# Finer steps, earlier loads and a fourth expert table in a two-layer kernel on one core

**Profiler page.** How to read it: one execution, slowest core, us unless ns; L and a number is a source line. 1 busy time by engine, 2 the same in 40 slices (tenths; PEclk the granted TensorE clock), 3 DMA queues, 4 the chain that set the end, 5 groups by cost and what they waited for, 6 DMA issues and landing times.

```text
span 568.4 us, 11153 instructions
## 1 busy us (share of the span) xinstructions
PE 463.6 (82%) x3502; PEld 349.1 (61%) x3502; DVE 388.7 (68%) x1123; ACT 311.6 (55%) x779; POOL 335.7 (59%) x451
## 2 busy tenths in 40 slices
PE   4788989999999799888998899787996778607773
PEld 2465757677676667566785767565784556506662
DVE  3377797988796878789797886877764363423333
ACT  2445375576668375646547675645676456404453
POOL 2005537458558476787578787663776565643555
PEclk9788999999999999998899999885797898857887
DMA  8332352634553635352552646288564553236421
GB/s 239 107 94 65 107 121 78 146 116 111 144 141 94 185 69 153 65 159 67 151 161 67 187 116 153 73 206 210 151 156 128 166 169 122 103 122 177 134 97 42
DMA packets 61354, 73.21 MB, mean 129 GB/s; under 512 B 17293, under 2 KB 48206, under 8 KB 61296
## 3 DMA queue, kind: packets, MB, share of 16 engines
q1 hardware_dynamic: 50624, 46.12, 29.4%
q0 software_dynamic: 8848, 25.44, 17.1%
q10 hardware_dynamic: 1824, 0.93, 0.6%
HBM read 44.19 MB, written 19.22 MB: 112 GB/s over the span
## 4 chain that ended last, share of the span: by engine, by line
PE 29%; DVE 21%; POOL 14%; issue 13%; ACT 8%; DMA 8%; SPq 4%; another core or an unknown queue 3%; POOLq 0%; ACTq 0%; DVEq 0%
DVE kq_in L559 5%; PE bank L1252 4%; DMA y<-in_hidden 4%; PE bank L518 3%; POOL sorted_rows L1037 2%; ACT rows L970 2%; PE bank L605 2%; PE bank L536 2%; PE bank L1229 2%; DVE y L941 2%; POOL rstd L962 2%; ACT os L1286 2%; DVE gt L609 2%; DMA front<-in_hidden_t 1%
## 5 line engine op out<-in xcount | busy, mean ns | idle before, releaser
L1291 POOL DMA_INDIRECT out<-os,xs_token x71 | 70.3, 990 | 53.0 <-ACT os L1286 21.0
L1037 POOL DMA_INDIRECT sorted_rows<-rows,index x64 | 72.8, 1138 | 27.5 <-POOL index L1033 13.6
L559 DVE SCALAR_TENSOR_TENSOR kq_in<-shared,conv_w,kq_in 128x256 f32<-128x256 f32 x144 | 72.9, 562 | 9.9 <-ACT kq_in L553 9.7
L518 PE MATMUL bank<-front 128*64 128x256 f32 x512 | 65.0, 407 | 12.4 <-DMA bias_t<-in_bias_t 7.3
L1252 PE MATMUL bank<-shared,front 128*128 x220 | 64.4, 445 | 10.7 <-ACT rs L1271 9.7
L605 PE MATMUL bank<-front 128*128 128x256 f32 x256 | 60.8, 384 | 1.1 <-ACT shared L524 1.1
L1252 PEld LDWEIGHTS bank<-shared,front 128*128 128x128 f32 x220 | 47.1, 225 | 20.7 <-issue 13.4
L518 PEld LDWEIGHTS bank<-front 128*64 128x64 f32 x512 | 37.8, 146 | 34.3 <-issue 8.3
L605 PEld LDWEIGHTS bank<-front 128*128 128x128 f32 x256 | 47.0, 191 | 9.3 <-ACT shared L524 2.0
L970 ACT ACTIVATE rows<-y,rstd 128x256 f32<-128x256 f32 x64 | 33.2, 590 | 19.3 <-POOL rstd L964 13.5
L1256 DVE BATCH_NORM_STATS2 st<-bank 128x6 f32<-128x256 f32 x55 | 21.0, 422 | 27.7 <-issue 10.5
(11 more groups left out here) (213 smaller groups left out, 1226.0 us busy)
## 6 DMA issues: line engine op xcount, KB each, us to landing
front<-sorted_rows SPq DMA_DIRECT2D x71, 130.0 KB
front<-in_hidden_t SPq DMA_DIRECT2D x16, 512.0 KB
decay<-gate_clear SPq DMA_DIRECT2D x16, 512.0 KB
y<-in_hidden POOLq DMA_DIRECT2D x16, 512.0 KB
q<-kq_in SPq DMA_DIRECT2D x64, 64.0 KB
carry<-carry_rows SPq DMA_DIRECT2D x32, 128.0 KB, 2.8
hq<-hq SPq DMA_DIRECT2D x64, 64.0 KB
shared<-in_w_expert SPq DMA_DIRECT2D x2, 1024.0 KB
```

Of the source, the lines that this page charges most:

```text
L518: ins = pe.matmul(halves[half(side), kind, :, :], w[:, k, kind * D:(kind + 1) * D], pairs[:, k, side, :, :], start=k == 0, stop=k == KH - 1)
L559: dve.scalar_tensor_tensor(dst, raw[g][:, kind, :, tap:tap + P], conv_w[:, kind, tap:tap + 1], dst, ALU.mult, ALU.add))
L1037: pool.indirect_dma_start(sorted_rows[:, :], bass.IndirectOffsetOnAxis(index[i2][:, b:b + 1], 0), R[:, b, :], None, bounds_check=NE * REGI ...
L1291: pool.indirect_dma_start(out[:, :], bass.IndirectOffsetOnAxis(xs_token[t % LOADS][:, i:i + 1], 0), os_[o][:, i, :], None, bounds_check=TO ...
```

**Starting point.**

| | before |
|---|---|
| median of 3 runs | 572.22 us |
| profiled execution | 569.64 us |
| its span | 568.4 us |
| PE busy | 463.6 us (82%) |
| DVE busy | 388.7 us (68%) |
| POOL busy | 335.7 us (59%) |
| ACT busy | 311.6 us (55%) |
| mean granted TensorE clock | 0.902 |

**Task.**

```python
# hidden: 16 sequences x 512 tokens x 256, float32
k, v, q = (causal_dwconv(hidden @ W.T) for W in (Wk, Wv, Wq))          # D = 64
alpha, eta, theta = gates(hidden)                                       # sigmoid, sigmoid, softplus
for c0 in range(0, S, 128):                                             # 4 chunks, state carried along
    g = clipped_grad_of_mem_loss(W_state, k[:, sl], v[:, sl])           # two 64x64 matrices per sequence
    S, W = scan over tokens:  S = eta*S - theta*g;  W = (1-alpha)*W + S
    out = W2_t @ silu(W1_t @ q)                                         # with the weights of each token
x = layernorm(hidden + rmsnorm(out @ Wo.T) * norm_g * (hidden @ gW.T + gb))
chosen = argmax(x @ gate_w.T)                                           # 8 experts, one for each token
x = layernorm(x + x + expert_w[chosen] @ x)
```

**Change tried.** Five things at once: `yield` is put between the parts of a step that belong to different engines, and the expert layer is split in five generators, one for each stage; the first three weight loads have a semaphore each, and the second x block is issued ahead of the state loads; one Tanh is executed ahead of the first use; the eight padding rows are read by one multiple register load without bounds check; a table of 4 tiles after 15 units stands between those of 14 and 16 units, which leaves 20 tiles to the last. ORDER is new: 2,375 steps in place of 1,029.

```diff
-TABLES = ((12, 40), (14, 8), (NC * G, NT - 48))
+TABLES = ((12, 40), (14, 8), (15, 4), (NC * G, NT - 52))
...
+        first_tanh = sb("first_tanh", [P, 1])
...
-        s_proj, s_load, s_expert = sem("s_proj"), sem("s_load"), sem("s_expert")
+        s_kv, s_qu, s_ae, s_proj, s_load, s_expert = (sem(name) for name in ("s_kv", "s_qu", "s_ae", "s_proj", "s_load", "s_expert"))
...
-            (s_proj, w_kv[:, :, :], halves("w_kv")),
-            (s_proj, w_qu[:, :, :], halves("w_qu")),
-            (s_proj, w_ae[:, :, :], halves("w_ae")),
+            (s_kv, w_kv[:, :, :], halves("w_kv")),
+            (s_qu, w_qu[:, :, :], halves("w_qu")),
+            (s_ae, w_ae[:, :, :], halves("w_ae")),
...
-            (nc.sync if s is s_proj and j % 2 else nc.scalar).dma_start(dst, src).then_inc(s, 16)
+            (nc.sync if s is not s_load and j % 2 else nc.scalar).dma_start(dst, src).then_inc(s, 16)
+        nc.sync.dma_start(x_t[1][:, :, :], dram["hidden_t"][0, 1]).then_inc(s_xt[1], 16)
         for dst, src in late_loads:
             nc.sync.dma_start(dst, src).then_inc(s_load, 16)
...
-        for e in (nc.tensor, nc.scalar):
-            e.wait_ge(s_proj, 16 * n_proj)
+        nc.scalar.wait_ge(s_proj, 16 * n_proj)
         filled(nc.scalar)
+        nc.scalar.activation(first_tanh[:, :], eps_ln[:, :], ACT.Tanh)
...
-        if c == 0 and g == 0:
-            load_next(c, g)
...
-        for name, w in (("kv", w_kv), ("qu", w_qu)):
+        for name, w, s_w in (("kv", w_kv, v["s_kv"]), ("qu", w_qu, v["s_qu"])):
+            if c == 0 and g == 0:
+                pe.wait_ge(s_w, 16)
...
             mark("pe", n(f"{name}_ps"), ins)
+            yield
             wait("act", n(f"{name}_ps"), *halo)
...
-            for e in range(NE):
-                row = sp.value_load(pad_i[0:1, e:e + 1], min_val=0, max_val=NE * REGION - P)
+            _, pads = nc.values_load_multi_w_load_instructions(pad_i[0:1, 0:NE], engines=[sp.engine], min_val=0, max_val=NE * REGION - P,
+                                                               skip_runtime_bounds_check_because="a count of tokens beyond the start of a region")
+            for e, row in enumerate(pads):
                 sp.dma_start(sorted_rows[bass.ds(row, P), :], v["pad_row"][:, :]).then_inc(s_pad, 16)
...
-    def experts():
-
-        for t in range(PAIRS + 2):
-            for stage, lag in ((load, 0), (turn, 0), (scale, 2), (multiply, 1), (send, 2)):
-                if 0 <= t - lag < PAIRS:
-                    stage(t - lag)
-                    yield
-
-
-    steps = dict(x0=experts(), y0=table(0), m0=table(1), z0=table(2), w0=weights())
+    def each(stage):
+
+        for t in range(PAIRS):
+            yield from stage(t)
+
+
+    steps = dict(x0=each(load), x1=each(turn), x2=each(multiply), x3=each(scale), x4=each(send), y0=table(0), m0=table(1), n0=table(2), z0=table(3), w0=weights())
```

More of the change, by code:

```diff
@@ L254, in build @@
         n_proj = sum(s is s_proj for s, _, _ in loads)
-        n_load = len(loads) + len(late_loads) - n_proj
+        n_load = sum(s is s_load for s, _, _ in loads) + len(late_loads)
         s_fill, s_const = sem("s_fill"), sem("s_const")
@@ L331, in all_ready @@
             e.wait_ge(s_const, n_const)
-            e.wait_ge(s_prep, n_prep)
         def filled(e):
@@ L534, in project @@
         i_ae, bank = grab(pro, n("ae"))
+        if c == 0 and g == 0:
+            pe.wait_ge(v["s_ae"], 16)
         for k in range(KH):
@@ L546, in project @@
         for kind in range(3):
+            if kind:
+                yield
             wait("act", n("kv_raw"), n("q_raw"), *halo, *last)
@@ L599, in project @@
             v["prepare_gate"](dve)
-            all_ready(pe)
+            pe.wait_ge(v["s_prep"], v["n_prep"])
         for two_of in range(2):
@@ L692, in respond @@
             pro.freed_by(i, n(f"kq{side}"))
+            if not side:
+                yield
         yield
@@ L731, in learn @@
         z = bank[:, 0:2 * P]
+        if c == 0 and g == 0:
+            all_ready(pe)
         wait("pe", n("conv0"), p("w2_t"))
@@ L925, in epilogue @@
         mark("pe", n("wo_ps"), ins)
+        yield
         wait("act", n("wo_ps"), o("rms"))
         for b in range(NB):
+            if b == 2:
+                yield
             prev = n(f"ssq{b - 1}") if b else o(f"ssq{NB - 1}")
@@ L944, in epilogue @@
                 epi.freed_by(held[b % 2][0], n(f"gated{b}"))
+            if b < NB - 1:
+                yield
         yield
@@ L981, in epilogue @@
             epi.freed_by(i, n(f"rt{k}"))
+            if k < KH - 1:
+                yield
         yield
@@ L1331 @@
-    "z0x0x0x0x0x0x0x0x0x0x0x0x0x0x0x0x0x0x0x0x0x0x0x0x0x0x0x0x0x0x0x0x0x0x0x0x0x0x0x0x0x0x0x0x0x0x0x0x0x0x0x0x0x0x0x0x0x0x0x0"
-    "x0x0x0x0x0x0x0x0x0"
+    "p1p0p0p0p0p0p1p0p1p0p0p0p0p0p0p0p1p0p1p0p1p0p0p0p0p0p1p1p1p4p2p0p1p1p1p1p1p0p1p1p1p1p1p1p1p1p0p0p0p0p0l0p0p1l0p1l0s0p1s0"
+    "l0p0l0s0s1p1l0s0l0l0s0l0l0s1l0l0s0p1l0l0s0l1s0p1l0s1s0s0s0p1p2p3s0p2p2l1p1p2l0p2p2p2s1p2p2l0s1p2s1l0l1s0p2p2p2p2p2p1p2p2"
+    "p2p2p2s0p2l1s2l1l1s1s0s0p1l0s2l1l1l0p2l1l1p5l1l1l1s1l1l1l1r0r0r0s1l2p2s2s1l1l2l1l1s1r0s2p2s1l1r0s2s2r0p2s2p3s2p3s1p3p3p3"
@@ new lines @@
+    "p3l2s1r0p3p3r0p3p3p3p3p3p3p3p3p3p3p3l2p3p3r0p7p3p2s1l2r1e0p2l2s1r1l2l2e0r0l2e0p3l2l2e0r1e0e0s3l2l2l2s3r1r0e0e0p3p3l3l2p3"
+    "p2s2p3e0s2p3r1l3s3l2s2l2r1p4p4p3p4s2p4l2s3p4p4s3s2l3e0p4e0e0e0e0p4p4r1p4e0p4p3s3r0l3p4p4p4p4p4p4p4p4p4p3l3r1e0l2e0l3e0e0"
+    "p4r1l2e0r1r1s2l3s4l3e0l3e0s3e0l3r0r2e0r2s2l3s3l3e0p4p6p4s2e0s4l3r0p4l3r2s3e0e0r2e0l3l3s3l4e1s4l3e1l4l3p4s4e1e1r2r2p5r1s3"
+    "p5s3s4p5e0r2p5l4l4e0l3e0e1e1e1p5l4e1l4r2l4e0e1l3p5e0p5p5p5p5p5p5p5e0p5p5s3p5p5s4l4l4p5p5r1p5p4r2e2p5l4s4p4r3e0e2s3r3s3r3"
@@ new lines @@
+    "l4l4s3e1l4p5e1e1p5p4l4e2s5p5e1p5s4s5r1p5e2e1l4l4p5e1p5l5e1s4r2l4e1s4p6r2e1s4e1s4p5p6r3e1l5p6p6s5p6l4e2e2e2e0r3e2e0s4r3l5"
+    "s4p6p6p6p6s5s5r3p6p9p6p6p6p6s4e2p6l5p5p6p6p6p6p6e1e1r3r3e1l5r2l5s5r2r3p6s5s6e1p5r2e0p6e1l4e0l4e1r4l5e1e0s5p6l5r3s4e2r4e2"
+    "e1l5l5e2p6l5e1e2l5s6l5e3e2p6l5e2e3l5e1e3s6e2l6r3e2e1s5s5e3e2e2s5p7e2r4l5l6l5e1s5p7e3p7e3l5s6p7e3r4p7e1e3e3r4p7r4p7e2p7s6"
+    "l6e1r4l5e2e1l6s6p7p7l6l5s5p7p7e1p7p7p7l6p7p7p7p7p6e2p7e3e2p7r4e2e3p7r5e1p7p7r5e1e2e2r4l6e2l6e2p6l6e2r5l6s6p7e3e3p6p8e1p7"
@@ new lines @@
+    "e3s5p7s6s6e4l6p7e1e4l6l6r3e1r4l6e4s6e3e3e2p8r5s6p7s5e3e3r4s6e2e4r3e3e3s6r5l6p8s5e4r4e4e4p8pap8p8p8e4r5s6l7l6s6p8p8s6r5p8"
+    "p8p8p8p8p8p8e3p8e4s7p8p8p8p8l6s7e3p7l6e3e3r5e2p7s7p8e3l7p8e2l6p8e2e3p8l7e2l7l6p8r5r4e3e2e2e3l7l7l7r6e3l7l7r6e2r6e4e5pbr6"
+    "l7e3s8e2s7e4r4l7s7e2e4s8e4s7e5e4e5l7r5l7e4r5l7e5l8l7s7e4s8e3s7l8s7e4s7e4l7e4s7e4r6r6p9p9s7s8p9l7p9e5e5e3e5s8p9e5l7e5e3l7"
+    "s8r6l8e4l8r6p9p9e3l8p9r5l8l8p9e3l7p9p9l8p9p9p9s7s7r6e3l8p9p9p9s7p9p9p9e4p9e4e3p8e4l8e3e3s7p8e3p8e5r5l8e4l8e5e4r5p9l8r7e4"
@@ new lines @@
+    "p9l8e5p9e5r7p9e4s8e4l8s8e3s9r6r7e6e5p9s9s8s8l8r7e5l9p9p9e6e4r6e4e5l8e5e6s9e5pae5s8e6s9e4e5s9s8l9e6p9l8papae6r7e6s9r6papa"
+    "papae4l9par7e6s9e4s9e4papae6e4pal9r7papapae4papapapae5s8papae5p9s9s9e5l9l9e4p9e5r7l9l8pce5e5l9e5l9e5pas9r7s9r6pal9r7l9l9"
+    "e5e4r6r7l8e7l9r8sae6e4e6pas8s8e7s8e6sapae7e6s9e5e6l9pal9s9sae4r8e6e7r7e6lar8l9e6sae6e6r8l9e5e6pbsapbpbpbe5pbe7e7l9r8e7e7"
+    "e5s9lalapbl9pbe5r8e5e7pbr8pbe5pbsapbe6pbpbpbpbpbpbpbpbe5pbe6e6e5palapbr7e6pae6pblar8lalal9r7pbe6lasalapbe6pblapbpae7e6la"
@@ new lines @@
+    "e6r8e7lar9e5s9sae5e5pbpbr9e8sbe7r8e7lar9e8sbe6e7salapbe8salalae7sae8e7e7pce6lbsbe7r8e7sbe7pce6pclbpcsar9lasbpce8lae8pce8"
+    "pcsbe8e8r8pclbr9r9r9pce6pcpclbe6pcpce6sapce6pcpcpcpepce6e7pcpclbpbpce6lbe7e8r9lbe7r8r9pblalbe7lbe7r8lbr9lae7e6e8r9lbsbe7"
+    "e8sapce6lbe8e7e8e6e7lbrapdpcralbe9sbrasae9lbsbpclcsbr9e8sae8e9pce9sce8e8sblbe8e8sbscsce7lce9lbe9pde9pdlblbe7pdpdrae8pde9"
+    "e8e9scscrapdrae7e7pdlcsblclcpde8e7lclbrapde7pdlce7pdpde8pdscpde7r9pdrapdpdlcscrae7pdpde8pcr9pde7e8lcpde8lce9rblce8e9rbsb"
@@ new lines @@
+    "e8e7lce8sdlce9e9eae9lcpce7sbpceapde9rbearae9pdsce9eae9e8sblce9pdsclde9pdeaeapde8raeaeasdpdrbpdsce9e9e9lce9scpdeasdscsdld"
+    "perbpfsdsce8perae8pee9pee8sde8ldlcsdpesde9rbeaeapee9pee8eapeearbpepepdpdpee9e8pee8e9lclcpepeeae8pee9e8pepepepeperbrbldld"
+    "ebrceblde9ldrcseldebeasesdrbeaeapeebpeeasdpeearce9rcealdldrbraebebebebldsesdldraldeaeaealdealesee9ebe9e9eaeae9e9sercldrc"
+    "easdpfealee9pfldeasee9ldserceapfleldpfpfsee9rcebebebe9eapfpfsdeapfrceaebldleearbpfpflerdebeapfpfpfrdeaececrdebeclepeleeb"
@@ new lines @@
+    "ebebpfpfpfebrdpfpelepfebearbperbecpflelfecleecececlfebeaeapfebpelfpfeceaebpfsfebleebeblew0serdrdeblelepepfsfebpfrdleebeb"
+    "eblflfebebpfrdeaebeblfy0ebeblfsfeby0rdpfecececlfececeby0pfedpflelfsfedpfy0sfy0ecebpfecseebecedlfy0edlepfececsfy0ecededed"
+    "x0edx0eclfselex0seselfecececsflew0rew0lfsfx1ecsfx0x0sfx1x2lfrex1ecx1sfx1edsfx2edededx1edededx2x2ecrex3lfx3x4x2x2ecx4ecx2"
+    "x1x2edx3x2edlfx3edx1ecedx0x4sfx2lfedx1rex2x2rerex4x4x0x0edreecedx3x4edx1x2lfx1edx3edecx2reecx2x4lfx4ecx2x4ededx0edecedx0"
@@ new lines @@
```

(9 more changed lines are left out.)

20 lines of the change are left out of this document (4 added, 16 removed).

**Effect.** The edit saved 4.1% of the run time.

The changed kernel takes 545.63 us in the median of ten runs (541.45 to 552.07), the kernel before, in ten runs beside it, 568.64 us (564.46 to 573.02). The ratio is 0.9589, 95% interval 0.954 to 0.9638: 4.1% faster. A second set of runs gave 0.9591 (0.9542 to 0.964). Runs of one kernel lie some 10 us apart, some of them in a slower state that the ratios leave out and the medians do not, so a ratio need not be the quotient of two medians, and a few microseconds between two single profiled executions mean little by themselves.

What follows compares the result with a forecast made beforehand. The prediction took TensorE to bound the middle and waiting the two ends. From 572.2 us it took 6 (start), 13 (pads), 5 (last table) and 2 net (order): 546 us, between 532 and 560.

Steps and rivals of the forecast that it cites:

- can win little in the middle: From 60 to 350 us, PE about 90% busy: reordering gains about 5 us, 2 us net of costs.
- The feared waits on the in-order engines: Middle 290 us: 2,375 steps add waits; 28 us of them eat all gains, ending at 574 us; slower given 0.05.
- The 6 us at the start: Kernel start: a semaphore for each weight and x load ahead of the state loads save 6 us.
- The 13 us by the pads: Kernel end, SyncE's queue: eight registers loaded at once without check cut 16.93 us of pads to some 4, saving 13.
- The 5 us by two pairs less behind the pads: Last table, 24 to 20 tiles: two pairs less, about 4.7 us each; 5 of the 9 us counted.

**Why the prediction was right, and where its sum was not.**

The forecast was 546 us, the time 545.63. The direction and the size of the total were right; the division was wrong, and its errors cancelled: 8 us were forecast for the start and the order and 18 for the tail, and the runs gave 17.8 and about 5.5. That the time was met to within a microsecond is luck: the forecast took 26 us from 572.2 us, and the runs took 23.0 us from 568.64.

**The main cause is the new order together with the early start that it needs.** With both, and the pads and the tables as they were, the kernel took 0.9687 of the time before (0.9633 to 0.9741); with everything 0.9591. The new order without the early start reached only 0.9874 (0.9831 to 0.9916; 7.1 us), and the early start in the old order 1.0006 (0.9958 to 1.0055). The finer steps were not tried apart from the new order that uses them.

**That rewriting the order "can win little in the middle", 2 us net, is the step that failed most.** It read a PE that is busy 90% of the time as a bound. In the trace of the new order alone, the stretch from the first to the last unit's gradient norms (taken once for each of the 16 units) shrank from 360.0 to 342.2 us; it only begins 8.4 us later, at 52.58 us for 44.21, for want of the early start. PE's idle time between 60 and 350 us had been 23.5 us and fell to 12.9 in the changed kernel, with 134 more matmuls in the same stretch. Nearly half of those idle 23.5 us was won, where the forecast counted them mainly as room for losses. The feared waits on the in-order engines did not come in this stretch.

**The 6 us at the start were mis-sized, because the start has no size apart from the order.** The wait for the shared semaphore is gone: the first matmul comes at 5.06 us, before at 7.3. But in the old order the runs show no gain from it, although the first gradient norms came 6.3 us earlier in the profiled execution; what became of that lead is not settled. In the new order, where a projection of the second unit stands ahead of the last one of the first, the late second block of x stops PE until 18.27 us, and the first norms come at 52.70 us instead of 42.59. Added to the new order the start brings 0.9874 to 0.9687, 1.9% or 10.6 us; taken out of the changed kernel it costs 2.9%, 16.4 us.

**The 13 us by the pads rested on one of two causes of their slowness.** The pads' checked register loads were blamed. But in the kernel before, GpSimd's row of indirect transfers ended at 506.07 us, and behind it the last three pads, with their checks, came 1.1 us apart:

```profile
508.64 0.33 SPq L1098
...
509.74 0.33 SPq L1098
...
510.83 0.33 SPq L1098
...
505.10 0.97 POOL L1291 DMA_INDIRECT out<-os,xs_token  x1 [0.30 <-issue]
518.68 0.97 POOL L1291 DMA_INDIRECT out<-os,xs_token  x1 [12.61 <-ACT os L1286]
```

(first lines: the chain that ended last, start, us, what; last lines: GpSimd's timeline), and without the checks most instructions of SyncE's queue still took 0.7 us each, in the chain of the changed kernel:

```profile
473.98 0.04 SPq L1164
...
478.24 0.73 SPq L1164
...
479.69 0.73 SPq L1164
...
481.15 0.71 SPq L1164
```

What slows them there is a row of indirect transfers that GpSimd sends without a break at that time (473.2 to 488.2 us). With multiplications put between eight of those transfers the pads took 6.59 us for 14.24, and in a second profiled execution of the changed kernel, where the row had eight transfers instead of twelve, 9.72. The other cause, the check, is real too: beside rows of about equal length the pads took 3 to 6 us more with it (13.35 and 14.04 for 9.72 and 10.14 beside eight transfers, 19.39 for 14.24 and 13.49 beside twelve). Put back alone it brought the kernel to 0.9744 of the time before (0.968 to 0.9808), against 0.9589 (0.954 to 0.9638). So of 13 us the checks hold 3 to 6, and the two traces show only 2.7, 16.93 to 14.24, beside a row of ten transfers before the change and of twelve after it.

**The 5 us by two pairs less behind the pads counted the tiles of one table and left out the scatters still waiting from earlier ones.** After the first load behind the pads 31 output scatters were still to come instead of 29, one every 1.28 us at best, and that tail was 57.3 us long instead of 56.5. In the kernel with multiplications between the transfers the first load came 12.2 us earlier, but 37 scatters were left, the tail was 64.0 us long, and the kernel was no faster (0.9696, 0.9612 to 0.9779). That the scatters set the length of the tail is not shown: GpSimd was idle for 17.6 of the 57.3 us. The table's own worth stays open. With the new order the tail took 58.2 to 59.4 us with three tables and 55.4 to 57.3 with four, some 2 us; with the table undone alone the kernel took 0.9668 of the time before (0.9591 to 0.9744), which tells it neither from nothing nor from the 5 us forecast. Both tail parts together are worth 0.9687 to 0.9591, some 5.5 us, and the intervals just meet, so that this figure is the least certain of the four.

**What to carry to other kernels.**

Idle time of an in-order engine that is busy 90% is still a tenth of the span; ask what order would fill it before calling the stretch bound. An earlier load and the order that uses it are one change: measure them alone and together, since here one alone gave nothing that the runs show, the other 7 us, and the two together 18. Before counting a shorter issue as a gain at the end, count what is still queued on the engine that finishes last.

**What the runs showed of the hardware.**

While GpSimd sends indirect transfers one after the other without a break (0.97 us each, 0.30 between them), other engines are held up, here until some 2.4 us after a long row had ended: ScalarE and VectorE stood idle for 9.16 and 11.87 us until 490.6 behind a row of twelve that ended at 488.24 us, and for 10.20 and 12.89 us until 513.1 behind one of fourteen that ended at 510.65 us. By the traces, what the next instruction of each was to read was there before the engine fell idle: PE's transposes for ScalarE had ended at 478.10 and 500.37 us, its matmuls for VectorE at 477.66 and 499.93 us. SyncE's instructions took about 0.7 us each, plain register operations too, where 0.04 us is usual. With a multiplication of 1.06 us behind eight of the transfers this vanished at that place and appeared at the next unbroken row, and beside a row of eight transfers instead of twelve the pads of the same kernel took 9.72 us instead of 14.24. That a break lifts it is shown; what is held up inside the chip is not, nor whether the profiling has a part in it.

The Trainium skill, page "SBUF — State Buffer", section "SBUF: two separate sides", says that on the engine side only the port pair shared by VectorE and GpSimd is contended, and that TensorE and ScalarE wait for nobody. The trace is not explained by that rule alone: ScalarE's 9.16 and 10.20 us, and SyncE's slow instructions, go beyond a lock between VectorE and GpSimd.

The Trainium skill, page "Perfetto Trace Analysis", section "Summary: the profiler window per engine type", says that for a transfer issued by GpSimd the profiler's window ends with the writing of its descriptors and leaves out the movement of the data. The trace agrees as far as it goes: the scatters are recorded with 0.97 us each, whatever follows.
